# Every engine's list of work rewritten call by call in one new order

**Profile.** How to read it: one execution, slowest core, us unless ns; L and a number is a source line. 1 busy time by engine, 2 the same in 40 slices (tenths; PEclk the granted TensorE clock), 3 DMA queues, 4 the chain that set the end, 5 groups by cost and what they waited for, 6 DMA issues and landing times.

```text
span 401.3 us, 5392 instructions; the slowest of 8 cores (390.5 to 401.3 us)
## 1 busy us (share of the span) xinstructions
PE 347.3 (87%) x1776; PEld 271.7 (68%) x1776; DVE 263.2 (66%) x722; ACT 219.5 (55%) x420; POOL 210.0 (52%) x192
## 2 busy tenths in 40 slices
PE   7978899789969893999998899889988989899980
PEld 6333445465646773889796798778877877789880
DVE  0677764946358645487579648945893789379386
ACT  1498965554922792068507850894179327915700
POOL 1027724554085335048067657764876397733972
PEclk9999988878877885788899999999999999999995
DMA  6769910241014100000002000100100000000011
GB/s 189 256 172 284 188 50 17 54 107 52 0 29 130 52 2 1 0 0 2 0 2 52 2 0 21 34 1 2 29 25 1 2 1 2 0 1 2 0 54 52
DMA packets 10571, 18.72 MB, mean 47 GB/s; under 512 B 1840, under 2 KB 3760, under 8 KB 10544
## 3 DMA queue, kind: packets, MB, share of 16 engines
q1 hardware_dynamic: 10544, 18.38, 17.5%
HBM read 17.33 MB, written 1.05 MB: 46 GB/s over the span
## 4 chain that ended last, share of the span: by engine, by line
PE 24%; DVE 22%; POOL 17%; issue 15%; ACT 10%; POOLq 0%; DVEq 0%; ACTq 0%
PE ps_c L1462 5%; POOL g_lo L514 4%; POOL x_state L528 3%; POOL x_state L525 3%; PE ps_a L1431 3%; POOL w_lo L510 3%; DVE h_lo L885 3%; ACT wt_a L1174 3%; PE ps_a L1538 2%; DVE elu_t L875 2%; PE ps_d L1441 2%; POOL rstd_q L519 2%; PE ps_c L1512 2%; DVE stats_q L838 2%; ACT wt_bc L1145 2%
## 5 line engine op out<-in xcount | busy, mean ns | idle before, releaser
L514 POOL TENSOR_TENSOR g_lo<-elu_t,g_hi 128x512 fp32r<-128x512 f32 x48 | 61.8, 1311 | 29.8 <-ACT elu_t L1204 29.4
L519 POOL TENSOR_TENSOR rstd_q<-var_q,half 128x2 f32<-128x2 f32 (+1 forms) x27 | 19.3, 715 | 68.2 <-DVE var_q L845 68.1
L1563 PE MATMUL ps_d<-w_hi,g_hi 128*128 128x256 f32 x192 | 48.6, 290 | 5.3 <-ACT g_hi L1204 5.3
L1563 PE MATMUL ps_d<-w_lo,g_hi 128*128 128x256 f32 x192 | 47.3, 283 | 0.0
L1195 ACT CAST h_hi<-elu_t 128x256 fp32r<-128x256 f32 x24 | 9.7, 407 | 65.1 <-DVE elu_t L875 64.6
L1563 PEld LDWEIGHTS ps_d<-w_hi,g_hi 128*128 128x128 f32 x192 | 36.9, 192 | 6.4 <-ACT g_hi L1204 6.1
L510 POOL TENSOR_TENSOR w_lo<-w_stage,w_hi 128x512 fp32r<-128x512 f32 x16 | 20.1, 1280 | 33.1 <-ACT w_hi L1168 33.1
L1563 PEld LDWEIGHTS ps_d<-w_lo,g_hi 128*128 128x128 f32 x192 | 36.9, 192 | 0.3
L1538 PE MATMUL ps_a<-h_hi,w_hi 128*128 128x256 f32 (+1 forms) x96 | 33.7, 360 | 0.7 <-ACT elu_t L1204 0.7
L894 DVE TENSOR_TENSOR ps_d<-ps_d,x_state 128x512 f32<-128x512 f32 x12 | 8.3, 694 | 39.3 <-POOL x_state L528 33.5
L1545 PE MATMUL ps_a<-h_lo,w_hi 128*128 128x256 f32 (+1 forms) x96 | 27.4, 353 | 6.2 <-DVE h_lo L885 6.2
(11 more groups left out here) (171 smaller groups left out, 914.2 us busy)
## 6 DMA issues: line engine op xcount, KB each, us to landing
w_stage<-in_ff_w SPq DMA_DIRECT2D x16, 256.0 KB, 5.8
w_stage<-in_adjT SPq DMA_DIRECT2D x8, 256.0 KB, 7.1
adj_in<-in_adj SPq DMA_DIRECT2D x8, 256.0 KB, 4.8
adj_in<-in_ff_w SPq DMA_DIRECT2D x8, 256.0 KB, 3.2
xT<-in_xT SPq DMA_DIRECT2D x2, 512.0 KB, 5.1
wg<-in_gat_w SPq DMA_DIRECT2D x2, 512.0 KB, 6.7
x<-in_x SPq DMA_DIRECT2D x2, 512.0 KB, 8.1
out<-x SPq DMA_DIRECT2D x4, 256.0 KB, 2.6
```

Source lines behind the costliest of these rows:

```text
L514: nc.gpsimd.tensor_tensor(g_lo[:, c, :], whole[:, c % 2, :], g_hi[:, c, :].bitcast(F32), ALU.subtract).then_inc(q_glo, 1)
L519: nc.gpsimd.tensor_tensor(rstd[:, which, cols], var[:, which, cols], half[:, cols], ALU.pow)\
L1563: nc.tensor.matmul(ps_y[:, i // 2, (i % 2) * D:(i % 2 + 1) * D], g_hi[:, c, i * P:(i + 1) * P], w2(w, layer(q), c), start=(c == 0 and w is ...
```

**Old kernel.**

- time, median of 3 runs: 396.18 us (395.14 to 400.34)
- profiled execution, slowest core's span: 401.3 us
- spans of the 8 cores: 390.5 to 401.3 us
- TensorE matmul busy: 347.3 us (87%)
- TensorE weight loads busy (beside the matmuls): 271.7 us (68%)
- VectorE busy: 263.2 us (66%)
- ScalarE busy: 219.5 us (55%)
- GpSimd busy: 210.0 us (52%)

**Reference program.**

```python
def gat_layer(x, mask, W, a_src, a_dst, bias, concat):
    xl = (x @ W).reshape(B, N, H, F)
    e = leaky_relu(asrc[:, :, None, :] + adst[:, None, :, :], 0.2)
    attn = softmax(where(mask[..., None], e, -1e9), axis=1)
    out = einsum('bsdh,bshf->bdhf', attn, xl)        # then concat or mean, + bias

x = layernorm(x + gat_layer(elu(gat_layer(x, ...)), ...))
y = x
for l in range(3):
    si, sj = y @ attn_w[l, :d], y @ attn_w[l, d:]
    scores = leaky_relu(si[:, :, None] + sj[:, None, :] + attn_b[l])
    attn = softmax(where(mask, scores, -inf), axis=-1)
    h = layernorm(y + attn @ y, g1[l], beta1[l])
    ff = gelu(h @ W1[l] + b1[l]) @ W2[l] + b2[l]     # 256 -> 1024 -> 256
    y = layernorm(h + ff, g2[l], beta2[l])
out = layernorm(x + y)
```

**Modification.** Calls that did a whole step's part (`hi_products(q, i)`, `turn_weights`, `attend(q)`, `bends`, `moments`) are split into calls of one block, one chunk of 128 hidden columns or one product, each with its own wait. Then all five lists (SyncE's transfers too) are written out in one new common order. Steps 1 to 4 are a loop whose body is rotated against the old one on each engine; steps 0 and 5 are written out on their own. Accumulation groups of one PSUM bank are now interleaved: only the first product into a bank starts it. The amount of arithmetic is the same. The core of the diff, the first and last steps and most of the layers ahead of the loop left out:

```diff
...
             load_xT(0)
-            sp.wait_ge(s_first_in, 16 * 2)
-            sp.dma_start(wg1[:], t["gat_w1"]).then_inc(s_wg1, 16)
-            load_adjT(0)
-            sp.dma_start(bias1[:], t["gat_b1T"]).then_inc(s_bias1, 16)
-            load_adjT(1)
-            sp.dma_start(wg2[:, :, 0:D], t["gat_w2"].rearrange("(k p) n -> p k n", p=P)).then_inc(s_const, 16)
-            for j, name in enumerate(("att_dst2", "att_src2")):
-                broadcast(att2[:, j, :], t[name].rearrange("h f -> (h f)"), s_const)
+            for i in range(NB):
...
+            load_adjT(1, 1)
+            load_att0()
+            load_piece(0)
+            load_adj(2, 0)
             load_xT(1)
...
-            for q in range(STEPS):
-                more = q + 1 < STEPS
-                if q:
-                    inverse_deviation(1, second_half, q_var2, 2 * q, q_rstd2)
-                for c in range(FB):
...
+            for q in range(1, STEPS - 1):
+                forward_deviation(q - 1, 1)
+                for c in range(7):
                     gelu_lo(q, c)
-                    if q == 0 and c == 1:
-                        gat_inverse_deviation(1)
-                if q and layer(q - 1) < L - 1:
-                    next_x(q - 1, 1)
-                if not more:
-                    inverse_deviation(2, all_nodes, q_var3, 2, q_rstd3)
-                residual_h(q, 0)
-                inverse_deviation(1, first_half, q_var2, 2 * q + 1, q_rstd2)
-                if more:
-                    inverse_deviation(0, first_half, q_var1, 2 * q + 3, q_rstd1)
-                residual_h(q, 1)
-                if more:
-                    inverse_deviation(0, second_half, q_var1, 2 * q + 4, q_rstd1)
-                split_lo(late_pieces(q))
-                if layer(q) < L - 1:
-                    next_x(q, 0)
-            inverse_deviation(2, first_half, q_var3, 2 * B - 1, q_rstd3)
-            inverse_deviation(1, second_half, q_var2, 2 * STEPS, q_rstd2)
-            inverse_deviation(2, second_half, q_var3, 2 * B, q_rstd3)
+                next_scaled(q - 1, 1)
+                next_shifted(q - 1, 1)
+                gelu_lo(q, 7)
+                h_scaled(q, 0)
+                h_shifted(q, 0)
+                h_scaled(q, 1)
+                if q <= 3:
+                    late_lo(q, 0)
+                forward_deviation(q, 0)
+                h_shifted(q, 1)
+                if q <= 3:
+                    next_scaled(q, 0)
+                attention_deviation(q + 1, 0)
+                if q <= 3:
+                    next_shifted(q, 0)
+                    late_lo(q, 1)
+                attention_deviation(q + 1, 1)
+            h_scaled(5, 0)
...
+            for q in range(1, STEPS - 1):
+                if q <= 3:
+                    dot(q, 0, 0)
+                forward_sums(q, 1)
+                forward_moments(q, 0)
+                if q <= 3:
+                    dot(q, 0, 1)
+                forward_moments(q, 1)
+                if q >= 4:
+                    last_centre(q - 4, 0)
+                forward_variance(q, 0)
+                if q <= 3:
+                    dot(q, 1, 0)
+                if q >= 4:
+                    last_centre(q - 4, 1)
+                if q <= 3:
+                    dot(q, 1, 1)
+                attention_inverse(q + 1)
+                if q <= 3:
+                    forward_norm(q, 0)
+                    forward_norm(q, 1)
+                attention_residual(q + 1, 0)
...
+                attention_norm(q + 1, 0)
+                attention_norm(q + 1, 1)
+                attention_residual(q + 1, 2)
+                attention_residual(q + 1, 3)
...
+                h_whole(q + 1, 1, 0)
+                h_whole(q + 1, 1, 1)
+                forward_residual(q, 1)
+                h_lo_part(q + 1, 1, 0)
...
+                    less_mean(q, 1, 1)
                     columns(q, 1)
                     own_terms(q + 2)
-                    feed_forward_norm(q, 1)
-                else:
-                    last_centre(q, 1)
-                    if not more:
-                        last_norm(B - 1, range(0, 2), 2)
-                    last_residual(q, 1)
-            last_norm(B - 1, range(2, NB), 3)
+                    attention_masked(q + 2, 0)
+                    attention_masked(q + 2, 1)
+                if q >= 4:
+                    last_moments(q - 4, 0)
+                if q <= 3:
+                    attention_masked(q + 2, 2)
+                    attention_masked(q + 2, 3)
+                    attention_shifts(q + 2)
+                if q >= 3:
+                    last_input(q - 3)
+                forward_residual(q + 1, 0)
+                forward_sums(q + 1, 0)
...
+            for q in range(1, STEPS - 1):
+                gelu(q, 5, 0)
+                gelu(q, 5, 1)
+                gelu(q, 6, 0)
+                gelu(q, 6, 1)
+                gelu(q, 7, 0)
+                gelu(q, 7, 1)
                 for i in range(NB):
...
+                    attention_bend(q + 1, i)
                 for i in range(NB):
...
-            act.wait_ge(q_small, 16 * SMALL)
-            for q in range(STEPS):
-                more = q + 1 < STEPS
-                for c in range(FB):
-                    gelu(q, c)
-                    if more and c == (BEND_AFTER if q else FB - 1):
-                        bends(q + 1)
-                if more:
-                    exps(q + 1)
-                    keep_turned(q + 1)
-                split_hi(late_pieces(q))
-                if more:
-                    keep_h(q + 1, 0)
-                    keep_h(q + 1, 1)
+                    attention_exponent(q + 1, i)
+                for i in range(NB):
+                    keep_turned(q + 1, i)
+                if q <= 3:
+                    late_hi(q, 1)
+                keep_h(q + 1, 0, 0)
+                keep_h(q + 1, 0, 1)
+                keep_h(q + 1, 1, 0)
+                keep_h(q + 1, 1, 1)
+                gelu(q + 1, 0, 0)
...
+            def turn_block(q, i, j):
+                pe.wait_ge(q_exp, NB * q + i + 1)
+                if q + i + j == 0:
+                    pe.wait_ge(s_top, NB * (UNIT_OF_HEAD[-1] + 1))
+                if j >= 2:
+                    pe.wait_ge(q_wtT, NB * q + j - 1)
+                elif q and j == 0:
+                    pe.wait_ge(q_gelu, 2 * (FB * (q - 1) + 6))
+                mm = nc.tensor.transpose(ps_turn[:, (j + 1) % 2, i * P:(i + 1) * P], wt[:, i, j * P:(j + 1) * P],
+                                         ident[:])
+                if i == NB - 1:
+                    mm.then_inc(q_turn, 1)
+
+            def attend(q, i, j):
+                if i + j == 0:
+                    if layer(q) == 0:
+                        pe.wait_ge(s_x1, NB * (q + 1))
+                    else:
+                        pe.wait_ge(q_next, 4 * (q - 2) + 4)
+                pe.wait_ge(q_wtT, NB * q + j + 1)
+                if q == 0 and i % 2 == 0 and j == 0:
+                    pe.wait_ge(s_hT, B * HEADS - 1 + i // 2)
+                mm = nc.tensor.matmul(ps_agg[:, i // 2, (i % 2) * D:(i % 2 + 1) * D],
+                                      wtT[:, j, i * P:(i + 1) * P], state(q)[:, j, :],
+                                      start=(j == 0 and i % 2 == 0), stop=(j == NB - 1), skip_group_check=True)
+                if i % 2 and j == NB - 1:
+                    mm.then_inc(q_agg, 1)
 
...
+                pe.wait_ge(q_gelu, 2 * (FB * q + c) + 1)
+                if graph(q) == 0:
+                    pe.wait_ge(s_wlo, LAYER_PIECES * layer(q) + LAYER_PIECES // 2 + c // 2 + 1)
+                for w in (w_hi, w_lo):
+                    nc.tensor.matmul(y_block(i), g_hi[:, c, i * P:(i + 1) * P],
+                                     w2(w, layer(q), c), start=(c == 0 and w is w_hi and i % 2 == 0), stop=False, skip_group_check=True)
...
-            for q in range(STEPS):
-                more = q + 1 < STEPS
-                for f in range(2):
-                    for c in range(2):
-                        first_product(q, c, (f,))
-                for c in range(2, FB):
-                    first_product(q, c, row=more and c == (ROW_AT if q else FB - 1))
-                hi_products(q, 0)
-                hi_products(q, 2, range(0, FB // 4))
-                lo_products(q, 0)
-                hi_products(q, 1)
-                if more:
-                    turn_weights(q + 1, range(0, 2))
-                lo_products(q, 1)
-                if more:
-                    turn_weights(q + 1, range(2, NB))
-                hi_products(q, 2, range(FB // 4, FB))
-                if more:
-                    attend(q + 1)
-                lo_products(q, 2)
-                if more:
-                    turn_n(q + 1, 0)
-                hi_products(q, 3)
-                lo_products(q, 3)
-                if more:
-                    turn_n(q + 1, 1)
+            attend_two(1, 3)
+            half_hi(0, 0, 1, 0)
...
```

(240 more changed lines are left out.)

1957 lines of the change are left out of this document (1324 added, 633 removed).

**Effect.** New time over old: 0.849, so faster.

The kernel takes 337.49 us (median of 4 runs, 337.10 to 338.80); the one before takes 398.26 us beside it (4 runs, 395.14 to 403.93). The ratio is 0.849, 95% interval 0.842 to 0.857: 15% faster.

What follows compares the result with a forecast made beforehand. The prediction took TensorE, nearly full, to be held up by a chain through GpSimd to VectorE's addition of h. 396.2 us less 10 in the steps and 5 in the attention layers gave about 381 us, range 370 to 396.

Steps and rivals of the forecast that it cites:

- I put the gain at 5 us, a guess of a quarter: Attention layers ahead of the loop: new lists win back 5 us of TensorE's 19.7 us of idle time.
- The end stays as long: End of the kernel: its length does not change, so no gain or loss there.
- 2 us of 3.5 at each of five transitions: 10 us: Between the six steps: earlier next x and later bends win back 2 of TensorE's 3.5 idle us each, 10 us.
- strict order puts a product ahead of an operand that is later than the order supposes: TensorE's list: each transition waits 1 us more, layers ahead lose 5 us, about 406 us; slower by over 2%: 0.11.

**Why the prediction was wrong.**

The prediction said 381 us, range 370 to 396, faster; it is 337.5 us. The direction was right, the size was off by a factor of four (15 us forecast, 61 measured), mostly through one term. Between undisturbed cores (those of a mean granted clock above 0.92) the gain is 55.1 us, from 390.5 to 335.4.

**Main cause of the measured gain: the order ahead of the six steps.** With the new order there and the old one in the steps an undisturbed core takes 354.0 us where it took 390.5, 36.5 us less; with the two exchanged it takes 370.1. TensorE's idle time ahead of the first product with h falls from 34.5 us to 8.4: it waited some 25 times, 10.6 us for GpSimd's normalised weights, 6.9 once for the norm of step 0, 4.3 for VectorE's copies. Work that nobody needed yet, the splitting of the feed-forward weights, stood in GpSimd's list ahead of work that TensorE was waiting for; what the other engines' lists add to this is argued from the diff, no run separates it. Each engine takes its list in strict order, as the trace shows where GpSimd spends 7.39 us on six weight pieces before the 0.73 us deviation on which all hangs; the Trainium skill, "TensorE: Matmul & The Clock Gate", section "Architectural detail: the array is 16× 32×32, not 1× 128×128", says the same of ScalarE, VectorE and GpSimd (strict first in, first out), and this trace agrees.

**The failed step: "I put the gain at 5 us, a guess of a quarter" of 19.7 us of idle time ahead of the steps.** It measured 36.5 us. It was wrong three times. The idle time was read on the slowest core, whose TensorE ran at a granted clock of 0.83 ahead of the steps: the same work filled more time, and less idle time was seen. From 40 us to the first product with h, core 7 has 26.6 us of it (120.8 us long, 94.2 busy). Then, a quarter had no row behind it. With the lists rewritten, TensorE is idle 0.6 us of the 81.8 us between 40 us and its first product with h. The rows would have said that there was room: VectorE, the next busiest, was busy only 96.2 of 160.8 us, so no engine's amount of work kept TensorE waiting. And the busy time was put at nothing: for as many matmuls it fell by 9.3 us, from 126.3 to 117.0, beside the 26.1 us of idle time. Its matmuls had run in part at the lower clock (those that turn the normalised weights took 312 ns in the mean and take 275).

**"The end stays as long":** right, 11.0 us before and 10.1 after.

**"2 us of 3.5 at each of five transitions: 10 us", for the steps.** The size was too small: a step fell from 39.0 us to 35.7, 34.7 and 34.4 (the last three), and the steps' order is worth 20.4 us on an undisturbed core (18.8 us of the kernel's time, 356.3 against 337.5). The mechanism was wrong, so that the steps gained at all was no merit of it. It named VectorE's wait for h from GpSimd, 33.5 us in four steps, and two moves that remove it: next x (the two passes that scale and shift a step's output for the next layer) ahead of the last low part of GELU, and ScalarE's bends (leaky ReLU) behind the last GELU. With these two moves alone the wait goes as said, and an undisturbed core takes 395.5 us where it took 390.5: VectorE waits 37.3 us for TensorE at the same instruction instead. In one step of the old kernel TensorE ended the last of these products at 262.9 us and VectorE, with h there, started at 263.9: of its wait of 8.67 us, 1.0 was to be had. And TensorE waits 5.8 us for the low parts of GELU in three steps, where it waited 0.2, against 5.3 us for the high parts that it no longer waits. The sum of a wait says how long an engine stood, not that anyone waited for it. The products of all blocks that TensorE's new list mixes in were counted only as filling for a later softmax.

What shortens the steps is that the four lists fit each other. From the kernel with the new order ahead of the steps and the old one in them (356.3 us), TensorE's new list alone makes it slower by 6.7 us, VectorE's and GpSimd's alone by 3.4; the three together gain 8.9, and ScalarE's adds 9.9. TensorE's new list moves the key row, the first products of the next step's attention, behind the GELU products and mixes products of all blocks into the time of the softmax; by the waits it then needs n (the normed rows that h is made of) earlier from VectorE (2.8 us of waits in 87 us, where there was none) and the last GELU from ScalarE ahead of the bends (3.0 us of waits with the other three lists new, none with all four). That each list alone makes the others late is the reading of these waits; the lists of ScalarE, VectorE and GpSimd each alone were not run.

**The rival, "strict order puts a product ahead of an operand that is later than the order supposes"** (406 us), is a true mechanism, but not of this change: it is what the kernels with old and new lists mixed in the steps show, where steps last up to 40.2 us instead of 39.1. With all lists from one common order TensorE waits 2.0 us between 170 and 300 us.

**The clock** was not a term of the prediction. Ahead of the steps its mean was 0.94 on an undisturbed core. Keeping TensorE busy with useless products in three waits raised it to 0.99 and brought the first product with h 4.2 us forward (4.0 to 6.2 core by core); most of the 36 us is the waits themselves. The Trainium skill, "TensorE: Matmul & The Clock Gate", section "Part 1: The HAM clock gate (the "warmup" mystery)", says that the lower clock is the default and that activity releases it; the trace agrees, with 0.50, the lower of its two levels (1.2 GHz of 2.4), between 145 and 150 us behind 5 us in which TensorE was busy 1.27, and 1.00 throughout the new kernel's products. Part of the difference between the 55 us of an undisturbed core and the 61 of the medians is that the kernel before mostly had cores at a granted clock of 0.92 or less and the new one none.

Four moves of side work alone, out of the hundreds of the change, gave 10.0 us on an undisturbed core. Of these, 8.2 came behind the key row of step 0, where two deviations were put ahead of six weight pieces; the other moves gave 1.8, and a wait of 6.11 us for the next engine's copy came in their place. So part of the gain ahead of the steps is to be had by hand, but most isn't in any of these places. Which of the lists matters most there stays open, since they were not exchanged one by one.

**What to carry to other kernels.**

Where several engines each work through a strict list and the busiest is idle at many small places while no other engine is full, the room is at least the sum of those idle times. Here it was had nearly whole by ordering all lists from one common order, while one list or two of them in the steps made things worse, and single moves came back in part as a wait at the next engine. Ahead of every wait of the busiest engine, look what the engine it waits for did just before; side work that itself waits for a third engine is the first thing to move. Read idle time on a core with full clock, and take an engine's long wait as a cost only for what it lasts beyond the other things that the waiting instruction needs, and only when what follows makes the bounding engine wait.

**What was not expected of the hardware.**

- A lowered clock of whole cores came with the order in which TensorE idles. In 42 of 47 runs of the five kernels with the old order ahead of the steps, two or more cores had a mean granted clock of 0.92 or less, mostly in pairs (cores 0 and 1, 2 and 3, and so on); in 20 runs of the five kernels with the new order there, no core was below 0.977, although TensorE is busier there. The cause is not shown.
- The clock's loss behind a wait is short and cheap: it was below 1.00 on core 7 for some 5 to 15 us behind each of the three longest waits, and keeping TensorE busy in them brought the first product with h forward by 4.2 us of 160.8.
